# A decoder layer on 8 cores: the last residual added by TensorE in the down projection's group, and the last norm reading PSUM

## The chip, the cores and the metric

One Trainium2 chip, 8 cores. Each core computes two of the 16 sequences of 64 rows, that is 128 rows of 512 columns, one row per partition, with no exchange between cores. The metric is the device time of the slowest core in microseconds.

## The reference

```python
def _layernorm(x, axis=-1, eps=1e-05):
    m = jnp.mean(x, axis=axis, keepdims=True)
    v = jnp.var(x, axis=axis, keepdims=True)
    return (x - m) / jnp.sqrt(v + eps)

def _qlora_linear(x, wq, A, B):
    w = jnp.tile(wq, (1, 4))
    base = x @ w.T
    lora = x @ A.T @ B.T
    return base + lora * LORA_SCALING
...
gate = jax.nn.silu(_qlora_linear(x, w1q, a1, b1))
up = _qlora_linear(x, w3q, a3, b3)
return _qlora_linear(gate * up, w2q, a2, b2)
...
x = _layernorm(x + _L0_attn_ref(x), axis=-1)
x = _layernorm(x + _L0_xattn_ref(x, ctx_4096, L0_xattn_Wq, L0_xattn_Wk, L0_xattn_Wv, L0_xattn_Wo), axis=-1)
x = _layernorm(x + _L0_ffn_ref(x, L0_ffn_w1q, L0_ffn_a1, L0_ffn_b1, L0_ffn_w3q, L0_ffn_a3, L0_ffn_b3, L0_ffn_w2q, L0_ffn_a2, L0_ffn_b2), axis=-1)
return x
```

The feed-forward part goes from 512 to 1376 hidden columns and back, with a low-rank part of rank 2 and LORA_SCALING 0.5. `_L0_attn_ref` is an attention by autocorrelation, `_L0_xattn_ref` a cross attention with 16 heads of 96 over 4 key heads. All inputs and outputs are float32. The change lies in the last assignment: the residual `x +` and the norm after it.

## The kernel before

The kernel is one straight program per core. Each engine has its own stream of instructions, written out by hand in the order in which it runs them, and waits on semaphores for the others (`wait_ge`). There is no planner and no due time: the order on each engine is that of the source. The stages are: fetch x and the transform tables; autocorrelation by matrix products; first norm; cross attention over four key heads; output projection into two PSUM banks; second norm; gate and up projection in four quarters of 344 hidden columns; down projection; third norm; store.

The down projection is tiled over the hidden columns. The base weight is repeated four times, so the four quarters of the hidden rows Hb (128 x 344 each) are added up before the product. TensorE does most of that while it turns them (`turn_hidden`, L510): three groups of products with the identity EYE accumulate the quarters, transposed, into three PSUM banks (128, 128 and 88 hidden columns); GpSimd has added the first two quarters into HS. ScalarE copies the banks to HFT (L670). Then `down(c)` (L518) multiplies each of the three chunks of HFT with W2, into two PSUM banks `down_b[0]` and `down_b[1]`, one for each half of 256 output columns.

The low-rank part goes along: VectorE forms two sums over all 1376 hidden columns (L922), writes them into two columns of T2, TensorE turns T2 (L538), ScalarE copies the two rows into HFT behind the last 88 hidden columns (L674), and `down(2, True)` takes them in with 98 rows. Its two products release `down_ps`, half 0 first.

XN2 (128 x 512, SBUF) holds the rows after the second norm, the residual. ScalarE writes it at L664 and announces it by `x2n_done`, before the four gate activations. `keep_busy` (L281) issues products of zeros at three earlier places.

At the end (L925 to L935) VectorE adds a half of XN2 to a half of the product into ROWSB (L929), takes the half's statistics (`measure`, L743), does the same for the other half, aggregates (L747), adds epsilon (L748) and lets GpSimd take the power -0.5 (`root`, L693). Then `norm_half` (L752) normalises each half in place in ROWSB, with mean and RSTD as operands of one value per partition. The first half is stored by SP's queue (L221), the second by ScalarE's (L676). A `then_inc` on `dch` with `settle` is VectorE's wait for its own results.

Of the kernel before, what the change touches and what calls it, by code (L numbers as in the profile page):

```python
# [10 lines left out]
ALU = mybir.AluOpType  # L11
# [7 lines left out]
ROWS = BC * S  # L19
# [10 lines left out]
R = 2  # L30
LR = 6 * R
LP = 96
# [6 lines left out]
HALF = D // 2  # L39
# [40 lines left out]
def decoder_layer(nc, xT, ctxT, wkT, wvT, wqT, woT, w13, w2T, a13, b13, a2, fwd_even, fwd_odd, inv_even, inv_odd, consts, out):  # L80
    ctx = ExitStack()
    with ctx:
        def sb(name, shape, dt=F32):
            return ctx.enter_context(nc.sbuf_tensor(name, [P] + shape, dt))
# [4 lines left out]
        def sem(name):  # L89
            return ctx.enter_context(nc.semaphore(name))  # L90
# [20 lines left out]
        XT, ROWSB, CTX = sb("XT", [KD, ROWS]), sb("ROWSB", [D]), sb("CTX", [KD, ROWS])  # L111
        IT, CONSTS = sb("IT", [7, P]), sb("CONSTS", [3 * LAGS + P + 7])
        CT = CONSTS[:, 0:3 * LAGS].rearrange("p (t n) -> p t n", t=3)
        EYE = CONSTS[:, 3 * LAGS:3 * LAGS + P]
# [4 lines left out]
        W2 = sb("W2", [FC, D])  # L119
# [3 lines left out]
        with ExitStack() as front:  # L123
# [4 lines left out]
        SG, Hb, HFT, HS, UNUSED = (  # L128
            sb("SG", [4, FQ]), sb("Hb", [4, FQ]), sb("HFT", [FC, ROWS]), sb("HS", [FQ]), sb("UNUSED", [4, FQ]))
        XQ, XC, X2T, XN2 = sb("XQ", [2, P]), sb("XC", [P]), sb("X2T", [KD, ROWS]), sb("XN2", [D])  # L130
# [4 lines left out]
        st6, mv = sb("st6", [2, 2, 6]), sb("mv", [2, 2])  # L135
        epsb, junk = sb("epsb", [1]), sb("junk", [2, 1])
        vh, m4, r4, rs2, RSTD = sb("vh", [3, 1]), sb("m4", [1]), sb("r4", [1]), sb("rs2", [2]), sb("RSTD", [3, 1])
# [11 lines left out]
        T2 = sb("T2", [LP + R])  # L149
# [6 lines left out]
        x2_b, xf_b, lora_b, t2_b, g_b, u_b, hf_b, down_b = (  # L156
            bk[3], bk[6], bk[6], bk[2], [bk[0], bk[1], bk[2], bk[5]], [bk[7], bk[4], bk[6], bk[3]], [bk[7], bk[0], bk[1]], [bk[4], bk[6]])
# [13 lines left out]
        measured, rooted, r4_ready, normed, x1t_out = sem("measured"), sem("rooted"), sem("r4_ready"), sem("normed"), sem("x1t_out")  # L171
# [8 lines left out]
        x2_ps, x2t_out, row_folded, centred, x2n_done, low_done, low_ps, low_out, xf_ps, xf_hi, xf_lo, ta_ps, ts_hi, ts_lo, bs_hi, bs_lo = (  # L180
            sem("x2_ps"), sem("x2t_out"), sem("row_folded"), sem("centred"), sem("x2n_done"), sem("low_done"), sem("low_ps"), sem("low_out"), sem("xf_ps"), sem("xf_hi"), sem("xf_lo"), sem("ta_ps"), sem("ts_hi"), sem("ts_lo"), sem("bs_hi"), sem("bs_lo"))
        m4_ready = sem("m4_ready")
        rows_added, bs_cleared, t2_cleared, hft_cleared, pair_folded = (
            sem("rows_added"), sem("bs_cleared"), sem("t2_cleared"), sem("hft_cleared"), sem("pair_folded"))
        gate_ps, up_ps, silu_done, h_done, hf_ps, hft_out, down_ps = (
            sem("gate_ps"), sem("up_ps"), sem("silu_done"), sem("h_done"), sem("hf_ps"), sem("hft_out"), sem("down_ps"))
        dch, ach, busy_set, eps_set = sem("dve_chain"), sem("act_chain"), sem("busy_set"), sem("eps_set")
# [37 lines left out]
        def _(pe):  # L225
# [91 lines left out]
            for half in range(2):  # L317
                for im in range(2):
                    ins = pe.matmul(even_b[:, half * ROWS:(half + 1) * ROWS], IT[:, 2 * half + im], PR[:, 0, im, :], start=im == 0, stop=im == 1)  # L319
# [98 lines left out]
            for k in range(KD):  # L418
                ins = pe.transpose(x1r_b[:, k * P:(k + 1) * P], X1N[:, k, :], EYE)
# [50 lines left out]
            for k in range(KD):  # L470
                ins = pe.transpose(x2_b[:, k * P:(k + 1) * P], XN2[:, k * P:(k + 1) * P], EYE)
# [22 lines left out]
            for k in range(KD):  # L494
                ins = pe.matmul(lora_b[0:LP, 0:ROWS], A13[:, k, :], X2T[:, k, :], start=k == 0, stop=k == KD - 1)  # L495
# [14 lines left out]
            def turn_hidden(rows, start, stop):  # L510
                o = 0
                for c in range(FC):
                    ins = pe.matmul(hf_b[c][0:FW[c], 0:ROWS], rows[:, o:o + FW[c]], EYE, start=start, stop=stop)
                    o += FW[c]
                    if stop:
                        ins.then_inc(hf_ps, 1)

            def down(c, last=False):  # L518
                k = LP + R if last else FW[c]
                for n in range(2):  # L520
                    ins = pe.matmul(down_b[n][:, 0:HALF], HFT[0:k, c, :], W2[0:k, c, n * HALF:(n + 1) * HALF], start=c == 0, stop=last)
                    if last:
                        ins.then_inc(down_ps, 1)

# [4 lines left out]
            turn_hidden(HS[:], False, False)  # L529
            pe.wait_ge(h_done, 4)  # L530
            turn_hidden(Hb[:, 3, :], False, True)
            pe.wait_ge(loaded["w2"], 16)
            for c in range(2):
                pe.wait_ge(hft_out, c + 1)
                down(c)
            pe.wait_ge(low_done, 2)
            pe.wait_ge(silu_done, 3)
            pe.matmul(t2_b[0:LP + R, 0:ROWS], T2[:], EYE, start=True, stop=True).then_inc(low_ps, 1)  # L538
            pe.wait_ge(hft_out, 3)
            pe.wait_ge(low_out, 1)  # L540
            down(2, True)

        @block.scalar
# [182 lines left out]
        def _(dve):  # L726
            chain = [0]

            def mark(ins):
                chain[0] += 1  # L730
                ins.then_inc(dch, 1)
# [9 lines left out]
            def measure(n, half):  # L741
                c = slice(half * HALF, (half + 1) * HALF)
                mark(dve.bn_stats(st6[:, n - 1, half, :], ROWSB[:, c]))  # L743

            def aggregate(n):
                settle()
                link(dve.bn_aggr(mv[:, n - 1, :], st6[:, n - 1].rearrange("p a b -> p (a b)")))  # L747
                dve.tensor_scalar(vh[:, n, :], mv[:, n - 1, 1:2], EPS, None, ALU.add).then_inc(measured, 1)  # L748

            def norm_half(n, half):  # L750
                c = slice(half * HALF, (half + 1) * HALF)
                dve.tensor_scalar(ROWSB[:, c], ROWSB[:, c], mv[:, n - 1, 0:1], RSTD[:, n, :], ALU.subtract, ALU.mult).then_inc(normed, 1)  # L752


            dve.memset(BUSY[:], 0.0).then_inc(busy_set, 1)  # L755
# [8 lines left out]
            n = LAGS - 1  # L764
# [44 lines left out]
            for m in range(CH):  # L809
                src = q_b[0][:, m * P:(m + 1) * P].rearrange("p (b s) -> p b s", b=BC)  # L810
                dve.tensor_tensor(QC[0:HD, 0, :, m, :], src[0:HD], rb[0:HD], ALU.mult)
                ins = dve.tensor_tensor(QC[HPC * m:HPC * (m + 1), 0, :, CH, :], src[HD:P], rb[HD:P], ALU.mult)
# [70 lines left out]
            for n in range(2):  # L883
                c = slice(n * HALF, (n + 1) * HALF)
# [36 lines left out]
            for r in range(R):  # L921
                dve.scalar_tensor_tensor(out=UNUSED[:], in0=Hb[:], scalar=0.5, in1=A2[:, r], op0=ALU.mult, op1=ALU.mult,  # L922
                                         accum_out=T2[:, LP + r:LP + r + 1]).then_inc(low_done, 1)
                dve.wait_ge(low_done, r + 1)
            cols = [slice(n * HALF, (n + 1) * HALF) for n in range(2)]  # L925
            dve.wait_ge(x2n_done, 1)
            for n, c in enumerate(cols):
                dve.wait_ge(down_ps, n + 1)
                dve.tensor_tensor(ROWSB[:, c], down_b[n][:, 0:HALF], XN2[:, c], ALU.add).then_inc(rows_added, 1)  # L929
                dve.wait_ge(rows_added, n + 1)  # L930
                measure(2, n)
            aggregate(2)
            dve.wait_ge(rooted, 3)
            norm_half(2, 0)
            norm_half(2, 1)  # L935


# [56 lines left out]
```

## Time and profile before

| | us |
|---|---|
| median of 3 runs (lowest, highest) | 83.11 (82.42, 83.65) |
| the profiled execution | 83.51 |
| its span, first to last instruction on the slowest core | 81.7 |
| shortest span of a core in it | 79.0 |

| engine | busy us | share of the span |
|---|---|---|
| TensorE products | 71.6 | 88% |
| TensorE weight loads | 60.5 | 74% |
| VectorE | 43.2 | 53% |
| ScalarE | 37.9 | 46% |
| GpSimd | 32.9 | 40% |

The span runs from the first to the last instruction of a core; the time of an execution also has what lies around it, 1.8 us here. Times in the timeline are counted from the start of the span. Products on TensorE are pipelined and their ends are modelled, so the distance between two starts says more than the duration of one. An f32 product has two records of each kind, one for each pass over the array.

### The profile page before, as it was taken

What the parts mean: (1) busy time and instruction counts of PE and PEld (TensorE: products, weight loads), DVE (VectorE), ACT (ScalarE), POOL (GpSimd) and SP (SyncE); (2) the same over time, 40 slices, a digit from 0 to 9 for tenths busy, and PEclk for the clock granted to TensorE, in tenths of its full rate; (3) what the DMA queues carried; (4) which work ended last, traced back from release to release, by engine and by line L of the source; (5) the groups of instructions that cost most, each with busy time, mean ns of one, the idle gap of its engine ahead of it and who ended that gap; (6) DMA issues with size and microseconds to landing.
All of it is one profiled execution on the core that took longest, in us unless ns stands there. A gap on an engine that the chain in (4) does not pass through costs nothing.

```text
span 81.7 us, 1311 instructions; the slowest of 8 cores (79.0 to 81.7 us)
## 1 busy us (share of the span) xinstructions
PE 71.6 (88%) x468; PEld 60.5 (74%) x469; DVE 43.2 (53%) x113; ACT 37.9 (46%) x101; POOL 32.9 (40%) x26
## 2 busy tenths in 40 slices
PE   4965999998899999999998999999999999997200
PEld 1254974997798977999987969898985999984000
DVE  1110019839303900341547997999968736792750
ACT  6001063412307359699889679994003237231000
POOL 7700010030719931950970972999940030300020
PEclk9999999999999999999999999999999999999955
DMA  2898999999999999599999820000000000000003
GB/s 15 291 119 257 307 297 316 324 343 310 313 313 334 342 337 352 160 285 283 280 275 369 352 79 5 0 8 0 0 0 0 0 0 0 0 0 0 8 0 128
DMA packets 3858, 13.90 MB, mean 170 GB/s; under 512 B 908, under 2 KB 1548, under 8 KB 3596
## 3 DMA queue, kind: packets, MB, share of 16 engines
q1 hardware_dynamic: 3708, 13.68, 54.8%
q10 hardware_dynamic: 144, 0.13, 0.5%
q8 instruction: 4, 0.07, 0.3%
q14 instruction: 2, 0.02, 0.1%
HBM read 13.42 MB, written 0.26 MB: 167 GB/s over the span
## 4 chain that ended last, share of the span: by engine, by line
PE 64%; issue 12%; DMA 8%; DVE 7%; ACT 2%; POOL 1%; SPq 1%; POOLq 1%; DVEq 0%
PE bank L251 14%; PE bank L377 11%; DMA FT<-in_fwd_odd 8%; PE bank L281 5%; PE bank L354 5%; PE bank L265 3%; PE bank L481 3%; PE bank L259 3%; PE bank L372 2%; PE bank L363 2%; PE bank L235 1%; PE bank L319 1%; PE bank L230 1%; POOL HS L721 1%; PE bank L495 1%
## 5 line engine op out<-in xcount | busy, mean ns | idle before, releaser
L712 POOL TENSOR_TENSOR WOL<-WO,WOH 128x1536 fp32r<-128x1536 f32 x4 | 13.8, 3451 | 10.9 <-ACT WOH L608 10.9
L281 PE MATMUL bank<-BUSY 128*128 128x512 bf16 x23 | 7.7, 493 | 1.3 <-DVE BUSY L755 1.2
L251 PE MATMUL bank<-XT,WQ 128*128 128x128 f32 x72 | 8.5, 275 | 0.0
L251 PEld LDWEIGHTS bank<-XT,WQ 128*128 128x128 f32 x72 | 8.3, 192 | 0.0
L693 POOL TENSOR_TENSOR RSTD<-vh,CONSTS 128x1 f32<-128x1 f32 x3 | 1.7, 556 | 15.1 <-DVE vh L748 12.9
L377 PE MATMUL bank<-WOH,OTH 128*128 128x256 f32 x24 | 6.3, 299 | 0.0
L715 POOL TENSOR_TENSOR W13L<-W,WKVR 128x688 fp32r<-128x688 f32 (+1 forms) x2 | 6.3, 3144 | 0.0
L281 PEld LDWEIGHTS bank<-BUSY 128*128 128x128 bf16 x24 | 2.7, 121 | 4.7 <-issue 2.4
L626 ACT ACTIVATE bank<-bank,nb 128x128 f32<-128x128 f32 x16 | 5.4, 338 | 1.7 <-DVE nb L819 1.7
L608 ACT ACTIVATE WOH<-WO 128x1536 fp32r<-128x1536 f32 x4 | 5.9, 1485 | 0.1
L377 PE MATMUL bank<-WOL,OTH 128*128 128x256 f32 x24 | 5.9, 281 | 0.0
L819 DVE TENSOR_REDUCE nb<-bank 128x4 f32<-128x512 f32 x4 | 2.8, 692 | 5.8 <-PE bank L354 5.8
L377 PE MATMUL bank<-WOH,OTL 128*128 128x256 f32 x24 | 5.3, 284 | 0.0
L354 PE MATMUL bank<-KC,QC 96*128 96x128 f32 x32 | 4.4, 279 | 0.4 <-ACT QC L618 0.3
L377 PEld LDWEIGHTS bank<-WOH,OTH 128*128 128x128 f32 x24 | 4.3, 189 | 0.3 <-issue 0.3
L354 PEld LDWEIGHTS bank<-KC,QC 96*128 96x128 f32 x32 | 3.9, 191 | 0.8 <-issue 0.8
L377 PEld LDWEIGHTS bank<-WOL,OTH 128*128 128x128 f32 x24 | 4.2, 188 | 0.0
L554 ACT ACTIVATE SQ<-bank 128x256 f32<-128x256 f32 x2 | 0.8, 383 | 7.5 <-PE bank L230 4.9
L765 DVE TENSOR_TENSOR CORR<-TE,bank 128x129 f32<-128x129 f32 x1 | 0.3, 291 | 7.5 <-PE bank L298 7.5
L372 PE MATMUL bank<-PT,VB 128*96 128x256 f32 x16 | 4.2, 384 | 0.0
L377 PEld LDWEIGHTS bank<-WOH,OTL 128*128 128x128 f32 x24 | 3.9, 188 | 0.2 <-DVE OTL L859 0.2
L834 DVE COPY PT<-bank 128x512 f32<-128x512 f32 x4 | 2.7, 686 | 2.1 <-PE bank L363 2.0
(177 smaller groups left out, 171.3 us busy)
## 6 DMA issues: line engine op xcount, KB each, us to landing
WQ<-in_wqT SPq DMA_DIRECT2D x4, 768.0 KB, 15.7
WO<-in_woT SPq DMA_DIRECT2D x4, 768.0 KB, 22.6
W<-in_w SPq DMA_DIRECT2D x1, 1376.0 KB, 10.7
A<-in_a SPq DMA_DIRECT2D x1, 1376.0 KB, 11.8
WKV<-in_wkT SPq DMA_DIRECT2D x1, 768.0 KB, 9.5
WKV<-in_wvT SPq DMA_DIRECT2D x1, 768.0 KB, 11.6
W<-in_w2T SPq DMA_DIRECT2D x1, 768.0 KB, 12.8
CONSTS<-in_consts SPq DMA_DIRECT2D x1, 261.0 KB, 6.6
```

Source lines behind the costliest of these rows:

```text
L251: ins = pe.matmul(dst[:, m * P:(m + 1) * P], wts[:, k, m * P:(m + 1) * P], act[:, k, :], start=i == 0, stop=i == KD - 1)
L259: ins = pe.matmul(kproj[:, m * P:(m + 1) * P], WK[:, j, m * P:(m + 1) * P], CTX[:, j, :], start=j == 0, stop=j == KD - 1)
L281: pe.matmul(dst[:], BUSY[:, 0:P], BUSY[:], start=True, stop=True)
L354: ins = pe.matmul(s_b[v % 2][:, u * P:(u + 1) * P], q, KC[0:HD, v, 2 * b:2 * b + 2].rearrange("p a b -> p (a b)"), start=True, stop=True)
L372: ins = pe.matmul(pv_b[v][0:HD, b * 2 * P:(b + 1) * 2 * P], VB[:, b, v * HD:(v + 1) * HD], PT[:, v % 2, 2 * b:2 * b + 2, :].rearrange("p a ...
L377: return pe.matmul(wo_acc[n][:, 0:HALF], heads[:, v % 2, m, :], wts[:, v, m, n * HALF:(n + 1) * HALF], start=start, stop=stop)
L608: act.activation(WOH[:, v], WO[:, v], ACT.Copy).then_inc(wo_hi, 1)
L626: ins = act.activation(s_b[v % 2][:, u * P:(u + 1) * P], s_b[v % 2][:, u * P:(u + 1) * P], ACT.Exp, bias=nb[:, v % 2, u:u + 1], accum_out= ...
L712: pool.tensor_tensor(WOL[:, v], WO[:, v], WOH[:, v].bitcast(F32), ALU.subtract).then_inc(wo_lo, 1)
L715: pool.tensor_tensor(W13L[:, q], W13[:, q], W13H[:, q].bitcast(F32), ALU.subtract).then_inc(w13_lo, 1)
L819: dve.tensor_reduce(nb[:, v % 2, :], s_b[v % 2][:].rearrange("p (u k) -> p u k", u=4), AX.X, ALU.max, negate=True).then_inc(max_ready, 1)
L834: dve.tensor_copy(PT[:, v % 2], pt_b[:].rearrange("p (u r) -> p u r", u=4)).then_inc(pt_out, 1)
```

## The change

The add on VectorE is gone. TensorE adds the residual: for each half n one product of the identity EYE with the half of XN2 (`residual(n)`) goes into the same accumulation group as the down projection. Half 0's opens its group, ahead of `down(0)`; half 1's stands between T2's turning and `down(2, True)`, in the middle of its group. The last norm's statistics and its normalised rows are read from `down_b` in PSUM instead of ROWSB in SBUF; ROWSB is now only written, and stored from. T2 is turned by a transposition instead of a product with the identity. The semaphore `rows_added` and VectorE's wait on `x2n_done` go; TensorE waits for `x2n_done` instead.

```diff
--- before.py
+++ after.py
@@ -180,8 +180,8 @@
         x2_ps, x2t_out, row_folded, centred, x2n_done, low_done, low_ps, low_out, xf_ps, xf_hi, xf_lo, ta_ps, ts_hi, ts_lo, bs_hi, bs_lo = (
             sem("x2_ps"), sem("x2t_out"), sem("row_folded"), sem("centred"), sem("x2n_done"), sem("low_done"), sem("low_ps"), sem("low_out"), sem("xf_ps"), sem("xf_hi"), sem("xf_lo"), sem("ta_ps"), sem("ts_hi"), sem("ts_lo"), sem("bs_hi"), sem("bs_lo"))
         m4_ready = sem("m4_ready")
-        rows_added, bs_cleared, t2_cleared, hft_cleared, pair_folded = (
-            sem("rows_added"), sem("bs_cleared"), sem("t2_cleared"), sem("hft_cleared"), sem("pair_folded"))
+        bs_cleared, t2_cleared, hft_cleared, pair_folded = (
+            sem("bs_cleared"), sem("t2_cleared"), sem("hft_cleared"), sem("pair_folded"))
         gate_ps, up_ps, silu_done, h_done, hf_ps, hft_out, down_ps = (
             sem("gate_ps"), sem("up_ps"), sem("silu_done"), sem("h_done"), sem("hf_ps"), sem("hft_out"), sem("down_ps"))
         dch, ach, busy_set, eps_set = sem("dve_chain"), sem("act_chain"), sem("busy_set"), sem("eps_set")
@@ -518,7 +518,7 @@
             def down(c, last=False):
                 k = LP + R if last else FW[c]
                 for n in range(2):
-                    ins = pe.matmul(down_b[n][:, 0:HALF], HFT[0:k, c, :], W2[0:k, c, n * HALF:(n + 1) * HALF], start=c == 0, stop=last)
+                    ins = pe.matmul(down_b[n][:, 0:HALF], HFT[0:k, c, :], W2[0:k, c, n * HALF:(n + 1) * HALF], start=c == 0 and n == 1, stop=last)
                     if last:
                         ins.then_inc(down_ps, 1)
 
@@ -529,13 +529,20 @@
             turn_hidden(HS[:], False, False)
             pe.wait_ge(h_done, 4)
             turn_hidden(Hb[:, 3, :], False, True)
+            def residual(n):
+
+                pe.matmul(down_b[n][:, 0:HALF], EYE, XN2[:, n * HALF:(n + 1) * HALF], start=n == 0, stop=False)
+
+            pe.wait_ge(x2n_done, 1)
+            residual(0)
             pe.wait_ge(loaded["w2"], 16)
             for c in range(2):
                 pe.wait_ge(hft_out, c + 1)
                 down(c)
             pe.wait_ge(low_done, 2)
             pe.wait_ge(silu_done, 3)
-            pe.matmul(t2_b[0:LP + R, 0:ROWS], T2[:], EYE, start=True, stop=True).then_inc(low_ps, 1)
+            pe.transpose(t2_b[0:LP + R, 0:ROWS], T2[:], EYE).then_inc(low_ps, 1)
+            residual(1)
             pe.wait_ge(hft_out, 3)
             pe.wait_ge(low_out, 1)
             down(2, True)
@@ -749,7 +756,7 @@
 
             def norm_half(n, half):
                 c = slice(half * HALF, (half + 1) * HALF)
-                dve.tensor_scalar(ROWSB[:, c], ROWSB[:, c], mv[:, n - 1, 0:1], RSTD[:, n, :], ALU.subtract, ALU.mult).then_inc(normed, 1)
+                dve.tensor_scalar(ROWSB[:, c], down_b[half][:, 0:HALF], mv[:, n - 1, 0:1], RSTD[:, n, :], ALU.subtract, ALU.mult).then_inc(normed, 1)
 
 
             dve.memset(BUSY[:], 0.0).then_inc(busy_set, 1)
@@ -922,13 +929,9 @@
                 dve.scalar_tensor_tensor(out=UNUSED[:], in0=Hb[:], scalar=0.5, in1=A2[:, r], op0=ALU.mult, op1=ALU.mult,
                                          accum_out=T2[:, LP + r:LP + r + 1]).then_inc(low_done, 1)
                 dve.wait_ge(low_done, r + 1)
-            cols = [slice(n * HALF, (n + 1) * HALF) for n in range(2)]
-            dve.wait_ge(x2n_done, 1)
-            for n, c in enumerate(cols):
+            for n in range(2):
                 dve.wait_ge(down_ps, n + 1)
-                dve.tensor_tensor(ROWSB[:, c], down_b[n][:, 0:HALF], XN2[:, c], ALU.add).then_inc(rows_added, 1)
-                dve.wait_ge(rows_added, n + 1)
-                measure(2, n)
+                mark(dve.bn_stats(st6[:, 1, n, :], down_b[n][:, 0:HALF]))
             aggregate(2)
             dve.wait_ge(rooted, 3)
             norm_half(2, 0)
```

## Rows read from the trace of the kernel before

**Rows 1.** Spans and mean granted clock by core

```profile
core 5: 79.0 us, clock 0.987
core 6: 81.7 us, clock 0.977
```

**Rows 2.** Timeline, 66 to 76: start, duration, engine, line, operation, xcount [idle before]

```profile
66.08 0.72 ACT L664 ACTIVATE XN<-XN,r 128x512 f32<-128x512 f32 x1 [1.48 <-DVE r L904]
...
71.38 0.82 PE L513 MATMUL bank<-CONSTS,Hb 128*128 128x128 f32 x6
...
72.19 1.59 PEld L521 LDWEIGHTS bank<-W,HFT 128*128 128x128 f32 x8 [0.21 <-issue]
...
74.05 0.08 DVE L922 DVE_READ_ACCUMULATOR UNUSED<-Hb,A 128x1 f32 x1
...
74.19 0.46 PE L538 MATMUL bank<-CONSTS,T 128*98 128x128 f32 x2
74.69 0.27 ACT L674 ACTIVATE HFT<-bank 2x128 f32<-2x128 f32 x1 [2.17 <-PE bank L538]
75.07 0.73 PEld L521 LDWEIGHTS bank<-W,HFT 98*128 98x128 f32 x4 [0.64 <-issue]
```

**Rows 3.** Timeline, 75.9 to 80

```profile
75.91 0.42 DVE L929 TENSOR_TENSOR ROWSB<-bank,XN 128x256 f32<-128x256 f32 x1 [1.77 <-PE bank L521]
76.37 0.43 DVE L743 BATCH_NORM_STATS2 st<-ROWSB 128x6 f32<-128x256 f32 x1
76.71 0.41 DVE L929 TENSOR_TENSOR ROWSB<-bank,XN 128x256 f32<-128x256 f32 x1
77.15 0.43 DVE L743 BATCH_NORM_STATS2 st<-ROWSB 128x6 f32<-128x256 f32 x1
77.61 0.21 DVE L747 BATCH_NORM_AGGREGATE mv<-st 128x2 f32<-128x12 f32 x1
...
78.67 0.73 DVE L752 TENSOR_SCALAR ROWSB<-ROWSB,mv,RSTD 128x256 f32<-128x256 f32 x2 [0.66 <-POOL RSTD L693]
...
79.44 0.38 ACTq L676 DMA_DIRECT2D out_rows<-ROWSB  x1
```

**Rows 4.** TensorE's timeline cut at 72.1, 75.6 and 76.1

```profile
71.93 0.27 PE L513 MATMUL bank<-CONSTS,Hb 128*88 128x128 f32 x1
...
75.39 0.81 PE L521 MATMUL bank<-W,HFT 98*128 98x256 f32 x3
...
75.82 0.38 PE L521 MATMUL bank<-W,HFT 98*128 98x256 f32 x1
```

**Rows 5.** Timeline, 62.5 to 64: four f32 transpositions of 128 columns

```profile
63.31 0.66 PE L471 MATMUL bank<-CONSTS,XN 128*128 128x128 f32 x4
```

**Rows 6.** VectorE's forms: line op shapes xcount | busy us, mean ns | idle

```profile
L913 DVE SCALAR_TENSOR_TENSOR Hb<-bank,RSTD,SG 128x344 f32<-128x344 f32 x4 | 2.2, 574 | 1.8 <-ACT SG L667 1.4 <-PE bank L486 0.4
...
L752 DVE TENSOR_SCALAR ROWSB<-ROWSB,mv,RSTD 128x256 f32<-128x256 f32 x2 | 0.7, 409 | 0.7 <-POOL RSTD L693 0.7
...
L778 DVE TENSOR_TENSOR WF<-WM 128x256 f32<-128x256 f32 x1 | 0.4, 425 | 0.0
...
L906 DVE TENSOR_SCALAR TS<-bank,CONSTS 96x128 fp32r<-96x128 f32 x1 | 0.3, 348 | 0.0
...
L748 DVE TENSOR_SCALAR vh<-mv 128x1 f32<-128x1 f32 x2 | 0.3, 154 | 0.1
...
L890 DVE TENSOR_SCALAR m<-rs 128x1 f32<-128x1 f32 x1 | 0.2, 214 | 0.0
```

**Rows 7.** Timeline, 4 to 12: two early pairs of passes

```profile
9.86 0.64 PE L294 MATMUL bank<-CONSTS,SQ 128*128 128x129 f32 x2
10.29 0.64 PE L295 MATMUL bank<-CONSTS,SQ 128*128 128x129 f32 x2
```

**Rows 8.** Windows: length, busy of PE PEld DVE ACT POOL, granted clock, DMA, GB/s

```profile
74.00:76.00 2.00, 1.55 (x7) 0.93 (x6) 0.23 (x3) 0.27 (x1) 0.00 (x0) 1.00 0.00 0
...
78.00:80.00 2.00, 0.00 (x0) 0.00 (x0) 0.74 (x3) 0.00 (x0) 0.55 (x1) 0.50 0.01 4
```

## Prediction

> **What bounds the kernel now.** I read the span of each core first. The profiled execution is taken on core 6, 81.7 us long, while core 5 needs 79.0 us [rows 1]. The ends of both timelines look alike, so those 2.7 us come from the start, when inputs arrive, and the change touches nothing there. Next came the timeline of the last ten microseconds. It is a chain in which one engine works at a time, so a duration removed there comes off the span one for one.
>
> The reader should see three pieces in it. First, the down projection waits for the low-rank column. VectorE's second long product ends at 74.13 (74.05 + 0.08), and only then can TensorE turn T2, at 74.19; ScalarE copies two rows out at 74.69, and the last two products of the group load at 75.07 [rows 2]. TensorE's down products for c = 0 and 1 lie before that, under VectorE's 1.59 us products. Second, VectorE goes add, statistics, add, statistics, from 75.91 to the aggregate at 77.61 [rows 3], which is 1.70 us. Third, GpSimd takes the root, VectorE writes two halves of rows from 78.67, and the second half's store is issued at 79.44 [rows 3]. That store decides the end, since the first half's is earlier. Its issue and landing are unchanged.
>
> **Residual of half 0, ahead of down(0).** A 256-column f32 product takes two passes. In the last products two passes lie between the starts at 75.39 and 75.82, so a pass is 0.215 us and a residual 0.43 us [rows 4]. It stands in order on TensorE ahead of all down products, with T2's turning behind them. XN2 was written by ScalarE by 66.80 (66.08 + 0.72 [rows 2]), so its wait is free. When could TensorE begin? The last six turning passes run 71.38 to 72.20 [rows 2], and the last starts at 71.93 with 0.27 us to its end [rows 4]. A 128-column pass holds the array for (0.82 - 0.27) / 5 = 0.11 us. The array is free at 72.04, but down(0) loads only at 72.19, after ScalarE's first copy. That gap takes in part of the residual, which ends at 72.47.
>
> The eight down passes now load from 72.19 for 1.59 us, to 73.78 [rows 2], and the last then streams 0.215 us, to 74.00. Counted back, the first streams from 74.00 - 8 x 0.215 = 72.28. It now begins at 72.47, so all shift by 0.19 and the array is free at 74.19, just when VectorE lets T2 go. **Cost 0 us.** Without the cover of the gap ahead of down(0), it would be 74.43, 0.24 us late. Bounds 0 and 0.24; I take 0, because the residual waits for nothing that comes after 72.04.
>
> **T2 turned by a transposition.** The f32 product at line 538 has two records and 0.46 us; an f32 transposition elsewhere in the kernel has one record per chunk (four chunks, x4 in 0.66 us [rows 5]). One 128-column pass is spared: **-0.11 us**, if the rest keeps its pace. Bounds 0 (the pass is spared but not its time) and -0.19, the distance of the two passes now (74.19 to 74.65 - 0.27). ScalarE's copy then starts at 74.58, and the last load at 74.96.
>
> **Residual of half 1.** It sits between T2's turning and down(2), where TensorE waited for ScalarE. T2's two passes end at 74.65 now, the second of them 0.27 us long, so the first frees the array by 74.38, and 0.43 more is 74.81. The load cannot start before 74.96, so 0.15 us are left over. **Cost 0 us**. If that cover were gone, 0.43 us would be on the path.
>
> **Adds removed.** From the start of a half's last pass to VectorE's answer lie 75.91 - 75.39 = 0.52 us [rows 3, 4]. With everything 0.11 earlier, half 0 is answered at 75.80 and half 1 at 75.71 + 0.52 = 76.23. Statistics of half 0 run 75.80 to 76.23. The next instruction could follow after 0.34 us (76.37 to 76.71 [rows 3]), at 76.14, so half 1's statistics wait for TensorE and start at 76.23. What is late next is therefore TensorE, by 0.09 us. The aggregate follows 0.46 us later (77.15 to 77.61), at 76.69 in place of 77.61: **-0.92 us**, with T2's 0.11 in it. Also gone are the wait on rows_added and the add, 0.42 us each half.
>
> The statistics now read PSUM, of which the trace has no instance. I use the neighbours: 256 columns with a PSUM operand take 0.42 and 0.41 us at line 929, and with SBUF operands alone 0.425 [rows 3, 6]. So the place costs nothing by itself; bounds 0 and +0.06 us per instruction, the upper one being the largest fixed surcharge that the rows show on a VectorE instruction, that of a per-partition operand (0.214 - 0.154, lines 890 and 748 [rows 6]). I take 0, because the row of the same width has it.
>
> The Trainium skill ("VectorE: DVE Perf Modes", in the cycle table of "The TRN2 errata — SBUF-src ops pay a fixed extra latency per instruction") gives an instruction that reads PSUM a longer fixed part than one that reads SBUF, 120 against 58 cycles at 0.96 GHz. By that rule, as an estimate from this page, statistics and norm instructions would each be 0.065 us longer and the sum -0.46, where the row at line 929 shows no such surcharge.
>
> **Normalised rows from PSUM.** This is the part that gives something back. Now one takes 0.409 us with two per-partition operands, mean and RSTD, reading SBUF [rows 6]. A one-column VectorE instruction takes 0.154 us with constants and 0.214 with one such operand, so an operand costs 0.06. Without both, the 0.409 is 0.289, yet 256 elements take 0.425 without operands at line 778. So line 752 is faster per element than line 778. The rows from PSUM are not: 128 columns 0.348, 344 columns 0.574, with one operand each, 1.05 ns per element [rows 6]. At 256 columns that line gives 0.348 + 128 x 0.00105 = 0.482, and the second operand makes 0.54. **+0.13 us each, two of them in a row, +0.26 us.** Both lie on the path, as the second store waits for the second half. Bounds: 0, as if place didn't matter, and 0.26; inside them 0.14, if the second operand is hidden. I take 0.26, since two different rows (PSUM slope, operand cost) lead there and the 0.409 is explained by the same terms at double rate: 0.425 - 128 x 0.00105 + 0.12 = 0.41.
>
> The Trainium skill says that too ("VectorE: DVE Perf Modes", "Why PSUM operands drop a tier"): fp32 tensor_scalar runs at double rate only from SBUF. This is the rule that speaks against the change; the trace has the SBUF side of it, 0.409 us, and not the other.
>
> **Sum.** -0.92 + 0.26 = -0.66 us. Half two ends at 78.67 - 0.92 + 0.45 + 0.54 = 78.74 in place of 79.41, so the second store is issued near 78.77. The profiled execution took 83.51 us with a span of 81.7; both lose 0.66, giving 82.85 and 81.0. The median shown, 83.11, lies 0.40 below that execution, so I forecast 83.11 - 0.66 = 82.45 us.
>
> **Rivals.**
> 1. *The PSUM source of the norm is free.* Then the whole -0.92 stays: 82.2. For it: PSUM and SBUF are equal at line 929. Against: that instruction reads two tensors, and line 752 is the only fast one.
> 2. *Residual 0 makes T2 late.* TensorE starts it late, or the pass after a wait is longer, and the 0.24 appears ahead of line 538: -0.42 in all, 82.7. For it: the margin is nil. Against: the free gap from 72.04.
> 3. *A fixed surcharge on every PSUM read.* 0.06 us, the upper bound above, on the later statistics and on both norms, so -0.92 + 0.26 + 0.18 = -0.48: 82.65. For it: neither instruction has been seen on PSUM. Against: line 929. (The page's cycle rule above is of this kind.)
> 4. *Slower: TensorE's passes take twice as long from T2 on.* In the early rows a pair of 129-column passes starts 0.43 us after the pair ahead (9.86, 10.29 [rows 7]), so 0.215 a pass, twice the 0.11. At that pace T2 loses 0.11, residual 1 takes 0.86 and ends 0.3 late, and the four last passes add 0.86: +1.3, and 83.75 in all. It would decide if it began before about 75.0, and would need only half of its effect to wipe out the gain. For it: after TensorE's last pass the granted clock does fall, to 0.50 between 78 and 80 us [rows 8]. Against: it is 1.00, the 2.4 GHz level, between 74 and 76 us, though weight loads stood idle for 0.64 us in it [rows 2, 8], and the change puts work into that gap.
> 5. *The end is set elsewhere, no gain:* 83.1. Against: no other engine is working in the last 3 us.
>
> **How the numbers follow.** Forecast 0.58, rival 1 0.15, rival 2 0.14, rival 3 0.06, rival 4 0.03, rival 5 0.04. The mechanisms span -0.92 to -0.42 around 83.11, that is 82.2 to 82.7. The input stage moves more than they do: runs shown go from 82.42 to 83.65 and cores differ by 2.7 us, so I allow 0.6 below and 0.5 above, 81.6 to 83.2. A measurement of this kernel tells apart about 2%, 1.66 us. No case reaches a gain that big, and only rival 4 with an unlucky start a loss; the rest of both tails is scatter of the start. Faster 0.05, same 0.91, slower 0.04.
>
> **What the profile after would show.** Line 538's successor has one record, and ScalarE's last copy starts 0.11 earlier relative to the end of VectorE's products. If that distance grows, residual 0 is late. Two statistics instructions 0.43 apart with the aggregate 0.46 behind prove the removed adds; a distance of 0.34 means that TensorE is not the one waited for. The norm's mean duration, 0.54, 0.48 or 0.41 us, decides between forecast and rival 1. Statistics over 0.45 us would mean rival 3. I am wrong at large if TensorE's passes in the last group are not 0.215 us, or if the start of the kernel shifts by more than a microsecond on the slowest core.

## The result and the profile after

The changed kernel takes 81.62 us in the median of 6 runs (81.52 to 83.4), the one before 83.06 (82.42 to 83.65). The ratio of the runs is 0.985, 95% interval 0.980 to 0.990: 1.25 us less (0.86 to 1.63), clear of no change though below the 2% that the prediction took for what a measurement tells apart. A second measurement, on another occasion, gave 0.989 (0.983 to 0.994). The forecast was 82.45 us, 0.66 less than 83.11. The medians here and below are of all executions, while the ratios leave out those in a slower state, as the changed kernel's 83.4 us and, in one series, the many of the kernel before that took over 86 us.

The times of whole executions are blurred by the start. A sharper ruler is needed, and the trace has one. It is the distance from VectorE's last accumulator readout (the end of the low-rank sums) to the issue of the second store. It lies wholly in the stretch that the change touches. Before, it is 79.44 - 74.05 = 5.39 us [rows 2, 3]; in the changed kernel 77.37 - 72.78 = 4.59. Read on all eight cores, it is 5.39 or 5.40 before and 4.59 or 4.60 after, while the readout itself falls anywhere from 71.40 to 74.05 us before and from 71.15 to 72.78 after. So **the change is worth 0.80 us in the tail**; all distances below count from that row.

The timeline of the changed kernel, slowest core, answers to [rows 2] and [rows 3]. Columns are as there.

```profile
70.54 0.72 ACT L677 ACTIVATE HFT<-bank 128x128 f32<-128x128 f32 x3 [1.78 <-PE bank L513]
70.67 0.30 PEld L534 LDWEIGHTS bank<-XN,CONSTS 128*128 128x128 f32 x2
70.78 0.59 PE L534 MATMUL bank<-XN,CONSTS 128*128 128x256 f32 x2
71.00 1.70 PEld L521 LDWEIGHTS bank<-W,HFT 128*128 128x128 f32 x8
...
72.78 0.08 DVE L929 DVE_READ_ACCUMULATOR UNUSED<-Hb,A 128x1 f32 x1
72.91 0.13 PEld L544 LDWEIGHTS bank<-CONSTS,T 128*98 128x98 f32 x1 [0.21 <-DVE UNUSED L929]
72.94 0.29 PE L544 MATMUL bank<-CONSTS,T 128*98 128x128 f32 x1
...
73.07 0.60 PE L534 MATMUL bank<-XN,CONSTS 128*128 128x256 f32 x2
73.27 0.27 ACT L681 ACTIVATE HFT<-bank 2x128 f32<-2x128 f32 x1 [2.01 <-PE bank L544]
73.65 0.73 PEld L521 LDWEIGHTS bank<-W,HFT 98*128 98x128 f32 x4 [0.39 <-issue]
73.68 1.10 PE L521 MATMUL bank<-W,HFT 98*128 98x256 f32 x4
74.46 0.79 DVE L934 BATCH_NORM_STATS2 st<-bank 128x6 f32<-128x256 f32 x2 [1.60 <-PE bank L521]
75.29 0.21 DVE L754 BATCH_NORM_AGGREGATE mv<-st 128x2 f32<-128x12 f32 x1
...
76.35 0.99 DVE L759 TENSOR_SCALAR ROWSB<-bank,mv,RSTD 128x256 f32<-128x256 f32 x2 [0.66 <-POOL RSTD L700]
...
77.37 0.37 ACTq L683 DMA_DIRECT2D out_rows<-ROWSB  x1
```

Read it in four pieces. Residual 0 loads at 70.67, before ScalarE's copies are through, and the eight down passes follow; the last of them ends 0.32 us behind the readout, where it ended 0.13 behind it before (71.86 + 1.24 = 73.10, and before 72.94 + 1.24 = 74.18). T2's weights still load 0.13 us after the readout (0.14 before) and its product starts at 0.16 (0.14 before). T2's turning has one record, and ScalarE's copy starts at 0.49 instead of 0.64. Residual 1 runs from 73.07, and the last group loads 0.38 us after the copy's start, as before (75.07 - 74.69). The adds are gone: two statistics and then the aggregate. And the norm pair takes 0.99 us where it took 0.73. The start of the last passes before, which [rows 4] show only from their second record on, is this line:

```profile
75.10 1.10 PE L521 MATMUL bank<-W,HFT 98*128 98x256 f32 x4 [0.45 <-ACT HFT L674]
```

| piece | before | after | difference | forecast |
|---|---|---|---|---|
| (readout to the load of T2's turning, part of the next piece) | 0.14 | 0.13 | 0 | 0 |
| readout to ScalarE's copy | 0.64 | 0.49 | -0.15 | -0.11 |
| copy to start of the last passes | 0.41 | 0.41 | 0 | 0 |
| last passes to VectorE's first row | 0.81 | 0.78 | -0.03 | 0 |
| first row to aggregate | 1.70 | 0.83 | -0.87 | -0.81 |
| aggregate to second store | 1.83 | 2.08 | +0.25 | +0.26 |
| sum | 5.39 | 4.59 | -0.80 | -0.66 |

VectorE's forms in the changed kernel, for [rows 6] (shapes, count, busy us, mean ns of one):

```profile
L759 DVE TENSOR_SCALAR ROWSB<-bank,mv,RSTD 128x256 f32<-128x256 f32 x2 | 1.0, 538 | 0.7 <-POOL RSTD L700 0.7
...
L934 DVE BATCH_NORM_STATS2 st<-bank 128x6 f32<-128x256 f32 x2 | 0.8, 432 | 1.6 <-PE bank L521 1.6
...
L750 DVE BATCH_NORM_STATS2 st<-ROWSB 128x6 f32<-128x256 f32 x2 | 0.7, 414 | 0.0
```

The norm from PSUM takes 538 ns, the statistics 432 ns. The 414 ns from SBUF are those of the second norm (L750) in the same kernel. The statistics that stood in this place before the change read SBUF and took 427 ns, 0.43 each in [rows 3], so moving them to PSUM made them 0.005 us longer.

The windows answer to [rows 8], with the granted clock behind the five busy times:

```profile
72.00:74.00 2.00, 1.98 (x11) 1.30 (x10) 0.86 (x2) 0.27 (x1) 0.00 (x0) 1.00 0.00 0
74.00:76.00 2.00, 0.78 (x4) 0.35 (x2) 1.16 (x4) 0.00 (x0) 0.24 (x1) 1.00 0.04 8
```

The clock is 1.00, the 2.4 GHz level, up to the end of TensorE's last pass at 74.78 us and beyond.

### The profile page after: what moved, and what is told of

The parts are those of the page before. It is cut to its first block, busy times and chain, and to the rows that moved or that the text cites. A ratio compares the mean times of both kernels' runs of the same rounds, so it can differ in the third digit from the quotient of the medians.

```text
span 79.3 us, 1315 instructions; the slowest of 8 cores (77.9 to 79.6 us)
## 1 busy us (share of the span) xinstructions
PE 70.9 (89%) x471; PEld 60.2 (76%) x472; DVE 42.8 (54%) x111; ACT 37.9 (48%) x101; POOL 32.9 (42%) x26
## 4 chain that ended last, share of the span: by engine, by line
PE 62%; DVE 13%; issue 12%; DMA 5%; ACT 2%; POOL 1%; POOLq 1%; DVEq 1%; SPq 0%
PE bank L251 14%; PE bank L377 11%; PE bank L354 5%; DMA FT<-in_fwd_even 5%; PE bank L230 4%; PE bank L265 3%; PE bank L481 3%; PE bank L372 2%; PE bank L363 2%; PE bank L281 2%; PE bank L319 1%; POOL HS L728 1%; PE bank L259 1%; PE bank L495 1%; PE bank L235 1%
## 5 line engine op out<-in xcount | busy, mean ns | idle before, releaser
L281 PE MATMUL bank<-BUSY 128*128 128x512 bf16 x23 | 6.9, 455 | 1.3 <-DVE BUSY L762 1.2
L666 ACT ACTIVATE XN<-ROWSB,m 128x512 f32<-128x512 f32 x1 | 0.7, 721 | 6.5 <-DVE m L897 6.5
```

The source lines that it names most:

```text
L281: pe.matmul(dst[:], BUSY[:, 0:P], BUSY[:], start=True, stop=True)
```

## The experiments

**The changed kernel once more.** No edit. The question was whether all of the gain lies in the tail, or something ahead of it is faster as well.

> The changed kernel once more, timed beside the one before. Theory A (the whole gain lies behind VectorE's second long product): the distance from the last accumulator readout (0.08 us row) to the issue of the second store is 4.59 us again, 5.39 before, and the time falls by 0.8 us, a ratio of 0.990; the further 0.45 us of the first measurement (0.985) was scatter of the start. Theory B (something ahead of that point is faster too): the ratio stays at 0.985 or below, 1.25 us, and fast runs of the two kernels show a difference ahead of the readout.

Measured: readout to second store 4.59 us (on all eight cores 4.59 or 4.60); median 82.0 us against 83.07, ratio 0.9887 (0.983 to 0.994), 0.94 us. A tail of -0.80 us alone would be 1 - 0.80/83.1 = 0.990, inside this interval and just beyond the first, which ends at 0.9896. Nothing ahead of the readout differs in the instructions but residual 0, and the readout's mean over the eight cores was 72.22 before, 72.09 and 72.22 in the two profiles after.

The trace also shows where the scatter lies. VectorE scales the rows after the first norm at this row, before and after the change, each on its slowest core:

```profile
25.89 0.75 DVE L804 TENSOR_TENSOR XT<-X1T,bank 128x256 f32<-128x256 f32 x2 [3.37 <-PE bank L413]
...
24.64 0.75 DVE L811 TENSOR_TENSOR XT<-X1T,bank 128x256 f32<-128x256 f32 x2 [3.37 <-PE bank L413]
```

From it to the readout are 74.05 - 25.89 = 48.16 us before and 72.78 - 24.64 = 48.14 after. On all eight cores it is 48.14 to 48.17 before, 48.14 to 48.18 after and 48.15 to 48.20 in the repeat. So residual 0 changes nothing in that stretch, and what differs between cores and between executions comes ahead of this row, where both kernels have the same instructions. Theory A holds; the 0.45 us beyond it in the first measurement did not repeat in full (0.14 the second time).

**T2 turned by a product again.**

```diff
-            pe.transpose(t2_b[0:LP + R, 0:ROWS], T2[:], EYE).then_inc(low_ps, 1)
+            pe.matmul(t2_b[0:LP + R, 0:ROWS], T2[:], EYE, start=True, stop=True).then_inc(low_ps, 1)
```

> The changed kernel with T2 turned by a product in two passes again. Theory A: ScalarE's last copy starts 0.64 us behind the readout row instead of 0.49, everything behind it shifts by the same 0.15, so the readout lies 4.74 us ahead of the second store. If the 0.15 came from the residual products around it and not from the transposition, the distance stays 0.49 and 4.59. A residual that lacks cover behind the longer product would show as more than 0.38 us from ScalarE's copy to the loads of the last group.

The timeline of this kernel (T2's product has two records again):

```profile
72.54 0.08 DVE L929 DVE_READ_ACCUMULATOR UNUSED<-Hb,A 128x1 f32 x1
...
72.71 0.43 PE L544 MATMUL bank<-CONSTS,T 128*98 128x128 f32 x2
...
73.18 0.27 ACT L681 ACTIVATE HFT<-bank 2x128 f32<-2x128 f32 x1 [2.15 <-PE bank L544]
73.56 0.73 PEld L521 LDWEIGHTS bank<-W,HFT 98*128 98x128 f32 x4 [0.39 <-issue]
...
77.29 0.37 ACTq L683 DMA_DIRECT2D out_rows<-ROWSB  x1
```

ScalarE's copy starts 0.64 us behind the readout, the store 4.75. The transposition alone is worth 0.15 us, and residual 1 is still covered: copy to loads is 0.38. The median was 82.58 us, 0.58 above the changed kernel's in the same series; the chain is only 0.16 longer, so the other 0.42 is scatter, which a median of six can't get below here.

**The transposition alone, on the kernel before** (the same line changed the other way round).

> The kernel before with T2's transposition alone. Theory: ScalarE's last copy 0.49 us behind the readout row instead of 0.64, readout to second store 5.24 instead of 5.39 us, time 0.15 us lower, which this measurement can't tell from none. Rival (it was worth something only together with the residual next to it): 0.64 and 5.39.

```profile
73.79 0.08 DVE L922 DVE_READ_ACCUMULATOR UNUSED<-Hb,A 128x1 f32 x1
...
74.28 0.27 ACT L674 ACTIVATE HFT<-bank 2x128 f32<-2x128 f32 x1 [2.02 <-PE bank L538]
...
79.03 0.37 ACTq L676 DMA_DIRECT2D out_rows<-ROWSB  x1
```

Measured: copy at 0.49, second store at 5.24 us, exactly the 0.15. The parts add up. Median 82.6 us, ratio 0.989 (0.981 to 0.997). The chain alone would give 0.998, just outside that interval; the ten executions lie anywhere from 81.13 to 83.84.

**Both residuals left out.** This kernel leaves the residual out of its result; it is there for its time.

```diff
-                    ins = pe.matmul(..., start=c == 0 and n == 1, stop=last)
+                    ins = pe.matmul(..., start=c == 0, stop=last)
...
-            residual(0)
...
-            residual(1)
```

> The changed kernel with both identity products left out, so the residual is missing from the result. Theory (both residuals are hidden): every distance stays: readout row to T2's turning 0.13 us, to the second store 4.59 us, the time within 0.1 us of the changed kernel. Rival (they cost something after all): up to 0.24 us less ahead of T2's turning, or less than 0.38 us between ScalarE's copy and the loads of the last group.

```profile
73.95 0.08 DVE L927 DVE_READ_ACCUMULATOR UNUSED<-Hb,A 128x1 f32 x1
74.09 0.12 PEld L543 LDWEIGHTS bank<-CONSTS,T 128*98 128x98 f32 x1 [0.39 <-DVE UNUSED L927]
...
75.63 0.79 DVE L932 BATCH_NORM_STATS2 st<-bank 128x6 f32<-128x256 f32 x2 [1.60 <-PE bank L521]
...
78.55 0.37 ACTq L681 DMA_DIRECT2D out_rows<-ROWSB  x1
```

The statistics start 1.68 us behind the readout and the second store 4.60, as with the residuals (1.68, 4.59). Both identity products together cost nothing (0.01 us at most). The ratio to the kernel before, 0.989 (0.984 to 0.994), is that of the changed kernel too.

**Both residuals in the gap behind T2's turning.** This uses the cover up. `down(0)` now opens both accumulation groups, and neither residual opens one.

```diff
-            residual(0)
...
+            residual(0)
             residual(1)
```

> The changed kernel with residual 0 moved behind T2's turning too, so two identity products (four passes, 0.86 us) stand in the gap in which TensorE waits for ScalarE. Prediction's own reckoning: the gap holds 0.43 us and 0.15 more, so the last group is late by 0.28 us, readout to second store 4.87 us, and TensorE's idle ahead of T2 grows by 0.43 us less what was hidden. Rival (the gap is larger than it looks, since product ends are modelled): 4.59 as now.

```profile
72.65 0.08 DVE L929 DVE_READ_ACCUMULATOR UNUSED<-Hb,A 128x1 f32 x1
...
72.94 1.03 PE L534 MATMUL bank<-XN,CONSTS 128*128 128x256 f32 x4
...
73.81 1.03 PE L521 MATMUL bank<-W,HFT 98*128 98x256 f32 x4
74.51 0.79 DVE L934 BATCH_NORM_STATS2 st<-bank 128x6 f32<-128x256 f32 x2 [1.78 <-PE bank L521]
...
77.43 0.37 ACTq L683 DMA_DIRECT2D out_rows<-ROWSB  x1
```

The last passes begin at 1.16 us instead of 0.90, the statistics at 1.86 instead of 1.68, the store at 4.78: late by 0.18 to 0.19, where the reckoning said 0.28. So the gap holds 0.43 + 0.24 us, 0.09 more than predicted. The count of passes is right: four passes from 0.29 end at 0.29 + 0.86 = 1.15, and the last group starts at 1.16. The error was in the other term. The prediction took the load row as the moment at which the array must be free. But a first pass after a wait is longer from start to start than its followers, 75.39 - 75.10 = 0.29 us against 0.215 [rows 4 and the line above], and the array may still be taken in that time. Here, where no wait is left ahead of them, the four last passes take 1.03 us instead of 1.10, so a start late by 0.26 makes an end late by only 0.18 to 0.19. The ratio to the kernel before is 0.993 (0.988 to 0.998), as the chain's 0.61 us would give.

**Residual 0 twice.** This uses up the other cover, the one ahead of T2. The first half of the result gets its residual twice.

```diff
             residual(0)
+            pe.matmul(down_b[0][:, 0:HALF], EYE, XN2[:, 0:HALF], start=False, stop=False)
```

> The changed kernel with a further identity product of half 0 ahead of down(0), so the first half gets its residual twice. The prediction took the margin ahead of T2's turning for nil: then T2 is 0.43 us late, readout row to turning 0.56 us instead of 0.13, to the second store 5.02 us. Rival (a margin is left, the trace of the changed kernel shows 0.21 us of idle ahead of T2's load): late by 0.22 us, 4.81 us.

```profile
72.62 0.08 DVE L930 DVE_READ_ACCUMULATOR UNUSED<-Hb,A 128x1 f32 x1
73.01 0.13 PEld L545 LDWEIGHTS bank<-CONSTS,T 128*98 128x98 f32 x1
73.22 0.27 PE L545 MATMUL bank<-CONSTS,T 128*98 128x128 f32 x1
...
73.53 0.27 ACT L682 ACTIVATE HFT<-bank 2x128 f32<-2x128 f32 x1 [2.42 <-PE bank L545]
...
77.64 0.37 ACTq L684 DMA_DIRECT2D out_rows<-ROWSB  x1
```

The prediction's reckoning holds: T2's product starts 0.60 us behind the readout, not 0.16, ScalarE's copy is 0.42 late, and the second store lies at 5.02 (5.00 to 5.02 on the eight cores). A further pass pair is on the path in full. The row of weight loads is misleading here: loads idle for 0.21 us ahead of T2's in the changed kernel, but that idle time was no margin. The ratio to the kernel before is 0.995 (0.992 to 0.999); the chain's 0.37 us would be 0.996.

**Norm from SBUF, with ScalarE copying.** ScalarE is idle under the aggregate and the root. VectorE waits for both copies before its first half.

```diff
+            for n in range(2):
+                act.wait_ge(stat_done, n + 1)
+                act.activation(ROWSB[:, n * HALF:(n + 1) * HALF], down_b[n][:, 0:HALF], ACT.Copy).then_inc(rows_copied, 1)
...
-                dve.tensor_scalar(ROWSB[:, c], down_b[half][:, 0:HALF], mv[:, n - 1, 0:1], RSTD[:, n, :], ...)
+                dve.tensor_scalar(ROWSB[:, c], ROWSB[:, c], mv[:, n - 1, 0:1], RSTD[:, n, :], ...)
```

> The changed kernel, but ScalarE copies each half from PSUM to ROWSB after its statistics, under the aggregate and the root, and the norm reads ROWSB as before the change. Theory (the place of the operand sets the rate): the norm takes 0.41 us instead of 0.54, the pair 0.73 instead of 0.99, readout to second store 4.33 us; the time falls 0.26 us below the changed kernel. Rival (something else in the tail made the norm longer, such as the fresh result of the root): it stays at 0.54 and 4.59. Second rival: the copies end after the root (readout + 3.5 us) and take the gain back.

```profile
72.84 0.08 DVE L933 DVE_READ_ACCUMULATOR UNUSED<-Hb,A 128x1 f32 x1
...
74.99 0.74 ACT L685 ACTIVATE ROWSB<-bank 128x256 f32<-128x256 f32 x2 [1.39 <-DVE st L938]
...
76.41 0.74 DVE L763 TENSOR_SCALAR ROWSB<-ROWSB,mv,RSTD 128x256 f32<-128x256 f32 x2 [0.66 <-POOL RSTD L704]
...
77.18 0.37 ACTq L687 DMA_DIRECT2D out_rows<-ROWSB  x1
```

The pair is back at 0.74 us, the second store at 4.34, 0.25 ahead of the changed kernel. The copies end at 2.89, before the root, and cost nothing. The place of the operand is what makes the norm dear. Median 81.41 us, ratio to before 0.981 (0.975 to 0.987). Since that is a bigger gain than the chain's 0.987, it was run again:

> The kernel with ScalarE's copies and both norms on VectorE from SBUF once more, beside split_copied. Its second store lay 4.34 us behind the readout row, so by the chain the time should be 1.05 us below the one before, a ratio of 0.987; the first measurement gave 0.981 with an interval of 0.975 to 0.987. If the ratio comes out at 0.981 or below again, something besides the tail is faster.

Measured: 4.34 us again, and a ratio of 0.989 (0.984 to 0.995), which holds the chain's 0.987. The 0.981 did not repeat.

**The two halves on two engines.** VectorE first writes minus the mean into `nm2`; ScalarE adds it to the second half during the root and multiplies by RSTD behind it.

```diff
+            act.activation(ROWSB[:, HALF:D], down_b[1][:, 0:HALF], ACT.Identity, bias=nm2[:]).then_inc(rows_copied, 1)
+            act.wait_ge(rooted, 3)
...
+            act.activation(ROWSB[:, HALF:D], ROWSB[:, HALF:D], ACT.Identity, scale=RSTD[:, 2, :]).then_inc(rows_copied, 1)
...
-            norm_half(2, 1)
```

> The changed kernel, but ScalarE makes the second half: it takes the mean off during the root and multiplies by RSTD afterwards, while VectorE makes the first half from PSUM. Theory: the end is set by two norms in a row, so with one each the second store is issued about 0.45 us earlier, readout to store 4.15 us, and the time falls 0.4 us below the changed kernel, 1.2 below the one before. Rival: ScalarE's first step (0.45 us from PSUM) ends after the root, or its second takes over 0.9 us, and the store is issued no earlier than 4.5 us behind the readout.

Measured: VectorE's half takes 0.54 us and ScalarE's 0.51, both from 3.57 behind the readout; the stores are issued at 4.11 (ScalarE's) and 4.14 us (VectorE's half, on SP's queue). The last store is now 0.45 ahead of the changed kernel's. Median 81.84 us, ratio 0.987 (0.982 to 0.992).

**The same, with half 0 copied to SBUF for VectorE.**

> The version with ScalarE making the second half, and now the first half copied to SBUF by ScalarE as well, so that VectorE's only norm instruction reads SBUF. Theory (the tail is one chain, and each piece cut from it comes off the end): VectorE's norm takes 0.41 us and its store is issued 4.01 us behind the readout row, ScalarE's second store 4.11 us behind it, 0.48 us ahead of the changed kernel's second store (4.59); the time falls 0.45 us below the changed kernel, 1.25 below the one before (ratio 0.985). Rival: the copy of half 0 delays ScalarE's subtraction of the mean past the root (readout + 3.57), and the second store slips back to 4.3 us.

```profile
72.65 0.08 DVE L938 DVE_READ_ACCUMULATOR UNUSED<-Hb,A 128x1 f32 x1
...
76.21 0.41 DVE L768 TENSOR_SCALAR ROWSB<-ROWSB,mv,RSTD 128x256 f32<-128x256 f32 x1 [0.60 <-POOL RSTD L709]
76.21 0.51 ACT L690 ACTIVATE ROWSB<-ROWSB,RSTD 128x256 f32<-128x256 f32 x1
76.65 0.35 SPq L223 DMA_DIRECT2D out_rows<-ROWSB  x1
76.75 0.37 ACTq L692 DMA_DIRECT2D out_rows<-ROWSB  x1
```

VectorE's norm takes 0.41 us, the stores are issued at 4.00 and 4.10. The tail is 0.49 us shorter than the changed kernel's and 1.29 shorter than before. Median 81.33 us, ratio 0.989 (0.982 to 0.996). By the chain it is the shortest version; by whole times it can't be told apart from the changed kernel, whose ratio was 0.985 and 0.989.

**Statistics only when both halves are done.**

```diff
+            dve.wait_ge(down_ps, 2)
             for n in range(2):
-                dve.wait_ge(down_ps, n + 1)
```

> The changed kernel, but VectorE takes its first statistics only when both halves are done. This shows when half 1 is really done. If TensorE releases the halves two passes (0.43 us) apart, as the prediction had it, the first statistics start 2.11 us behind the readout row (1.68 + 0.43), the aggregate 2.89 (two statistics 0.32 apart, 0.46 to the aggregate). If VectorE's answer to half 0 came late and half 1 was done 0.36 us after it, as the distance of the two statistics now shows, they start at 2.04 and the aggregate at 2.82. If half 1 was done even earlier and VectorE itself sets the distance, below 2.00.

```profile
72.44 0.08 DVE L929 DVE_READ_ACCUMULATOR UNUSED<-Hb,A 128x1 f32 x1
...
73.35 1.10 PE L521 MATMUL bank<-W,HFT 98*128 98x256 f32 x4
74.56 0.76 DVE L934 BATCH_NORM_STATS2 st<-bank 128x6 f32<-128x256 f32 x2 [2.03 <-PE bank L521]
```

The same view cut at 75.0 shows the second of the two alone:

```profile
74.90 0.41 DVE L934 BATCH_NORM_STATS2 st<-bank 128x6 f32<-128x256 f32 x1
```

The first statistics start at 2.12 us (2.11 or 2.12 on the eight cores), 0.44 later than with their own wait (1.68). So TensorE does release the halves two passes, 0.43 us, apart, as the prediction had it. Yet in the changed kernel the second statistics start only 0.36 after the first (0.79 - 0.43), at 2.04, earlier than 2.12. Here an instruction that waits while the one ahead of it on VectorE is still running thus started 0.08 us sooner than one for which VectorE stood idle.

The two kernels show two things more. Without a wait between them the second statistics follow after 0.34 us (74.90 - 74.56), so in the changed kernel, with 0.36, TensorE holds VectorE up by only 0.02 us. And these second statistics read PSUM in 0.415 us, where the second norm's take 0.412 from SBUF in the same kernel. So the 0.432 elsewhere is not the price of PSUM.

## Why the prediction held, and where it was off

- **Sign and place: right.** The tail is one chain, and what is cut from it comes off the end: -0.80 us in the distances, on every core (rival 5 falls).
- **Residual 0 free, with no margin: right.** The early passes end 0.19 us later against the readout, as reckoned, T2's weights still load at 0.13 us, and the doubled residual put 0.42 us on the path (rival 2 falls).
- **Residual 1 free: right**; its spare time was mis-sized, 0.24 us instead of 0.15, because the load was taken for the moment at which the array must be free.
- **T2, -0.11: mis-sized.** It is -0.15. The step counted a pass's time on the array (0.11). The bound given, 0.19, the distance of the two starts after a wait, was as near as the value taken; how the 0.15 divides was not tested.
- **Adds removed, -0.81 without T2: mis-sized by 0.09.** The step that was off is "TensorE, by 0.09 us" as what is late next; it is 0.02. The release interval of 0.43 is right, but the prediction gave half 1's answer the same 0.52 us as half 0's, and it is 0.08 less with VectorE busy. The first row also comes 0.03 sooner after the passes than the add did. That goes with the instruction, not with the residuals or the transposition: it is 0.81 with the transposition alone, where the add is kept, and 0.78 with both residuals left out.
- **Norm from PSUM, +0.26: right, 0.25.** The duration worked out from a slope and an operand's cost, 0.54 us, was met by 0.538. Reading from SBUF takes it back in full (rival 1 falls). That it divides into a slower rate and the price of a second operand, as reckoned from two other kinds of instruction, was not tested apart; at one width only the total is shown. By the Trainium skill ("VectorE: DVE Perf Modes", "Why PSUM operands drop a tier") a float32 instruction of one tensor loses its double rate on PSUM; the trace agrees, 0.409 us to 0.538.
- **No fixed surcharge on PSUM (rival 3): right to 0.005 us.** The statistics take 0.432 us from PSUM where they took 0.427 from SBUF in the same place, and 0.415 against 0.412 where nothing is waited for. By the cycle table of "The TRN2 errata — SBUF-src ops pay a fixed extra latency per instruction" in the Trainium skill ("VectorE: DVE Perf Modes") it would be 0.065, an estimate from that page's 120 against 58 cycles at 0.96 GHz; the measurement decides. By its own sum rival 3 would be 83.11 - 0.48 = 82.63 us, not 82.65.
- **Slower passes (rival 4): no.** The last group still takes 1.10 us, at a granted clock of 1.00 from 72 to 76 us. The time of the group decides here, and not the clock's row (see the last section).
- **The time: 81.62 against 82.45.** 0.14 of the 0.83 us is the two mis-sized terms. In the two profiled executions the slowest core also reached its readout at 72.78 instead of 74.05 us; -1.27 and -0.80 make the 2.1 us between the spans. All but 0.02 of the 1.27 lies ahead of the scaling at 25.89 and 24.64 us, where the two kernels are the same. The prediction named this scatter, but could not forecast it, and 81.62 lies at the very edge of its range of 81.6 to 83.2: that the first median came out so low is luck, and the same kernel gave 82.0 the next time.

## What to carry to other kernels

Where the start of a kernel scatters by more than the change is worth, measure a distance inside the trace that begins behind the scatter: it told 0.15 us apart where medians of six missed by 0.4. An addition moved to TensorE is free only as far as a gap on the array takes it in, and idle time in the row of weight loads is not that gap; count passes. When a copy to SBUF is dropped so that an instruction reads PSUM, look whether that instruction had double rate, and whether an idle engine can make the copy under a wait that is there anyway.

## What was not expected of the hardware

- VectorE answered a release 0.08 us sooner when it was still busy with the instruction ahead (2.04 against 2.12 us behind the readout; one pair of kernels, 0.07 to 0.08 on their eight cores).
- The first pass of the last group, after its wait, took 0.29 us to the next start, where following passes took 0.215, and in that time the array may still be finishing earlier work: four passes ending at 1.15 us were followed by the next group at 1.16 and cost only 0.18 to 0.19 us.
- A float32 transposition of T2 in place of an identity product brought forward its reader by 0.15 us, alone (5.39 to 5.24) as in the changed kernel (4.75 to 4.59).
- The granted clock does not show every slow stretch. On the slowest core before, pairs of 129-column passes start 0.43 us apart at 9.86 and 10.29 [rows 7], and on core 0 of the same execution 0.22 apart (8.46 and 8.68). Yet the granted clock of the slow stretch, 9.5 to 10.5 us, reads 1.00, the 2.4 GHz level. Why is open.
